# When second expert weights and residual rows go out among the attention stage's value transfers

## The diff under test

The loads of `w2` for experts 0 and 2 are issued behind tile 2's value transfers, once `mixed_values` has run for four tiles; experts 4, 5 and 6 follow one tile later than before, 7 and 1 with tile 6, 3 with tile 7. Experts 1 and 3 wait for `mixed_values` of all eight tiles. The residual rows of tiles 0, 1 and 2 go out behind `values_in` of tiles 5, 6 and 7, and the others at the end, with no load of `w2` among them.

```diff
             def w2_load(e):
-                if e == 4:
+                if e < 4:
+                    sp.wait_ge(S["o_mm"], 4 if e % 2 == 0 else NT)
+                elif e == 4:
                     sp.wait_ge(S["v_mm"], NT)
                 sp.dma_start(w2[:, e * FC * D:(e + 1) * FC * D].rearrange("p (c d) -> p c d", c=FC),
...
             for t in range(2, NT):
                 values_out(t)
                 values_in(t)
+                if t >= 5:
+                    rows_kept(t - 5)
                 w1_load(t)
-                if t < 6:
-                    w2_load(t + 2)
-            sp.wait_ge(S["o_mm"], NT)
-            for t in range(NT):
-                if t < 4:
-                    w2_load(t)
+                for e in ((), (), (0, 2), (4,), (5,), (6,), (7, 1), (3,))[t]:
+                    w2_load(e)
+            for t in range(3, NT):
                 rows_kept(t)
```

## What the kernel has to compute

```python
x1 = _layernorm(x + attn_out, g1, be1)            # residual rows
gate_probs = jax.nn.softmax(x1 @ Wg + bg, axis=-1)
topk_p, topk_i = jax.lax.top_k(gate_probs, K)     # K = 2 of E = 8
topk_p = topk_p / jnp.sum(topk_p, axis=-1, keepdims=True)
comb = jnp.sum(jax.nn.one_hot(topk_i, E) * topk_p[..., None], axis=-2)
h = jax.nn.gelu(jnp.einsum('bsd,edf->bsef', x1, W1) + b1, approximate=False)
y = jnp.einsum('bsef,efd->bsed', h, W2) + b2      # W2: 8 x 1024 x 256
moe_out = jnp.einsum('bse,bsed->bsd', comb, y)
return _layernorm(x1 + moe_out, g2, be2)
```

## The kernel as it stood

| | |
|---|---|
| median of 3 runs (lowest to highest) | 418.62 us (417.0 to 422.36) |
| the profiled execution | 418.27 us, span 416.5 us |
| PE busy | 366.9 us (88%) |
| DVE busy | 224.2 us (54%) |
| ACT, POOL busy | 141.6 us (34%) each |
| chain that ended last | PE 70%; DVE 12%; DMA 7%; SPq 3% |
| granted TensorE clock, 170 to 185 us and 200 to 210 us | 1.00 and 0.50 |
| DMA share, 165 to 175, 195 to 200 and 205 to 210 us | 0.56, 1.05 and 1.01 |

### Its profile

One profiled execution on the slowest core, in us unless ns is written; L12 is line 12 of the kernel. 1 busy time (PEld: TensorE's weight loads), 2 busy tenths in 40 slices (PEclk: granted clock), 3 DMA queues, 4 the chain that ended last, 5 costly groups with the idle time before them and its releaser, 6 DMA issues.

```text
span 416.5 us, 7876 instructions
## 1 busy us (share of the span) xinstructions
PE 366.9 (88%) x2639; PEld 301.0 (72%) x2640; DVE 224.2 (54%) x592; ACT 141.6 (34%) x383; POOL 141.6 (34%) x189
## 2 busy tenths in 40 slices
PE   2899999968889999953579999999999999999990
PEld 2775574556657788731469987799999999999880
DVE  2642258435777878938753786423232423322796
ACT  2265516331434555342115243232232423223200
POOL 5021114145843665441244203214434332220012
PEclk9999999977989999995559999999999999999996
DMA  6956030150535556746921103301111101110612
GB/s 241 368 165 216 2 54 2 25 146 15 133 46 159 137 175 225 221 133 176 367 77 39 52 13 39 53 14 39 38 38 38 37 26 38 38 38 14 206 36 76
DMA packets 59668, 41.13 MB, mean 99 GB/s; under 512 B 35355, under 2 KB 54638, under 8 KB 59638
## 3 DMA queue, kind: packets, MB, share of 16 engines
q1 hardware_dynamic: 57462, 34.98, 28.2%
q0 software_dynamic: 2176, 5.77, 5.4%
HBM read 31.92 MB, written 8.82 MB: 98 GB/s over the span
## 4 chain that ended last, share of the span: by engine, by line
PE 70%; DVE 12%; DMA 7%; SPq 3%; issue 3%; ACT 3%; POOL 1%; DVEq 0%; POOLq 0%; ACTq 0%
PE ps L1134 17%; PE ps L1109 17%; PE ps L850 13%; PE ps L832 5%; PE ps L937 3%; PE ps L1007 3%; DMA values<-wv_a 2%; DMA sq<-mixture_x,slot_tok 2%; PE ps L919 2%; PE ps L926 2%; DMA w<-in_x 2%; SPq L405 1%; PE ps L1093 1%; PE ps L905 1%; PE ps L821 1%
## 5 line engine op out<-in xcount | busy, mean ns | idle before, releaser
L756 ACT ACTIVATE work<-ps,cols 128x128 f32<-128x128 f32 x184 | 49.9, 382 | 103.7 <-PE ps L1109 103.7
L1134 PE MATMUL ps<-w,work 128*128 x368 | 83.6, 380 | 1.3 <-DVE work L1673 1.2
L1134 PEld LDWEIGHTS ps<-w,work 128*128 128x128 f32 x368 | 68.1, 190 | 10.6 <-issue 2.2
L464 POOL TENSOR_TENSOR misc<-misc 128x1 f32<-128x1 f32 (+2 forms) x40 | 27.5, 689 | 78.1 <-DVE misc L1244 36.3
L575 POOL DMA_INDIRECT choices_y<-work,slot_row x21 | 21.0, 1000 | 74.8 <-DVE work L1673 60.0
L1109 PE MATMUL ps<-xgT,work 128*128 128x128 f32 x352 | 41.2, 275 | 0.2 <-issue 0.2
L1109 PEld LDWEIGHTS ps<-xgT,work 128*128 128x128 f32 x352 | 40.8, 192 | 0.7 <-issue 0.3
L1661 DVE COPY xgT<-ps 128x256 f32<-128x256 f32 x23 | 9.7, 424 | 56.4 <-PE ps L1093 56.3
L1109 PE MATMUL ps<-xgT,wqk_a 128*128 128x128 f32 x192 | 38.0, 280 | 1.2 <-DVE wv_a L1640 1.0
L567 POOL DMA_INDIRECT sq<-mixture_x,slot_tok x23 | 23.3, 1011 | 43.4 <-PE ps L1093 34.3
L1109 PE MATMUL ps<-xgT,wv_a 128*128 128x128 f32 x192 | 37.6, 278 | 0.0
(11 more groups left out here) (260 smaller groups left out, 633.7 us busy)
## 6 DMA issues: line engine op xcount, KB each, us to landing
w<-in_L_ffn_W SPq DMA_DIRECT2D x16, 1024.0 KB, 7.7
w<-in_x SPq DMA_DIRECT2D x6, 512.0 KB, 7.5
choices_y<-w SPq DMA_DIRECT2D x1, 2048.0 KB
w<-choices_y SPq DMA_DIRECT2D x8, 256.0 KB, 4.4
values<-wv_a SPq DMA_DIRECT2D x32, 32.0 KB, 3.8
work<-values SPq DMA_DIRECT2D x32, 32.0 KB, 2.4
mixture_x<-x SPq DMA_DIRECT2D x8, 128.0 KB, 7.6
out<-w SPq DMA_DIRECT2D x8, 128.0 KB, 1.7
```

The lines of the kernel that those rows point to most:

```text
L464: pool.tensor_tensor(dst, src, negh[:, 0:n], ALU.pow).then_inc(S[sem], 1)
L756: last = act.activation(gT[u][:, f * P:(f + 1) * P], bank(2 * u + f // 4, f % 4 * P, f % 4 * P + P), ACT.Gelu, bias=cols[:, ds(e * FC + (B ...
L1134: mm = pe.matmul(bank(4, 0, D), gT[u][:, f * P:(f + 1) * P], w2[:, ds(e * (FC * D) + f * D, D)], start=(f == 0), stop=(f == FC - 1))
```

## A guess before measuring

Up to about 216 us the attention stage's own chain, and behind it TensorE, was taken to set the end. +3 us at tile 6, less 0.5 to 1 for the dispatch, gave +2.3 us: 420.9 us, range 416.5 to 425.5.

## Timing with the edit

Change in run time: +1.0%.

| | before | after |
|---|---|---|
| median of 30 runs each (lowest to highest) | 418.16 us (416.64 to 422.36) | 423.11 us (419.41 to 425.26) |
| profiled execution, span | 416.5 us | 421.4 us |

The ratio is 1.0105, with a 95% interval from 1.0085 to 1.0125: the change costs about 4.4 us (0.0105 x 418.16).

A forecast was written before the change was run, and what follows sets the result against it.

The forecast's parts named there:

- the chain hangs on tile 6's value transfer: Attention stage: tile 6's value rows, issued at 172.68 us, hold ScalarE until 178.54 us; a slide there lands 1:1.
- the slide comes from a wait of the queue for mixed_values of tile 3: Queue behind tile 2: expert 0's load waits until 136.6 us; tile 3's values land at about 145, not 139.93 us.
- about 3 us of 5 are left at tile 6, because the queue has hardly any slack: Queue up to tile 6: transfers fill about 12 of 13 us per tile, so about 3 us of delay remain.
- the earlier residual rows give back 0.5 to 1 us: Dispatch: rows some 5 us earlier relieve dispatch(0)'s 5.92 us hold, worth at most about 0.5 to 1 us.
- the sum: Whole kernel: +3 us at tile 6, less 0.5 to 1 for the dispatch, gives +2.3 us.

## Looking back

### Why the prediction's direction was right, and which of its steps were not

The change costs about 4.4 us (ratio 1.0105, 1.0085 to 1.0125), where about 2.3 were forecast. The main cause is one 1 MB weight load more behind tile 2's transfers, two of w2 with one of w1 instead of one and one: the value rows behind it in the same queue land later, tile by tile, and at tile 6 ScalarE waits for them. With that load (expert 2's) moved from there to behind tile 7's transfers and all else of the changed kernel kept, it took 418.16 us, ratio 0.9996 (0.9952 to 1.004); with one such load alone moved forward to that place in the kernel before, 421.2 us, ratio 1.0071 (1.0028 to 1.0114).

- **That the chain hangs on tile 6's value transfer: right.** It was forecast that a slide there is paid 1:1, because ScalarE may not write the next tile's values before they have landed. ScalarE's wait grew from 3.4 to 5.5 us, and on TensorE the distance from attn_v(7), the product that runs while those values are under way, to attn_out(5), the first product held by that wait, grew by 2.15 us for a slide of 2.2. With the load of expert 6, which stands ahead of tile 6's values, moved behind tile 7's, though the slide at tile 3 remained, TensorE's wait there was 0.35 us instead of 4.22 and the kernel took 417.39 us, ratio 0.9998 (0.9969 to 1.0026).

- **That the slide comes from a wait of the queue for mixed_values of tile 3: wrong.** The forecast took the product at 135.72 us for tile 3. It was tile 5's; tiles 0 to 3 had run by then, the last of them here in the timeline of the kernel before:

```profile
110.51 1.16 PE L919 MATMUL ps<-w 128*128 128x128 f32 x8
```

  In the kernel after, the loads of w2 go out at 131.50 us, right behind the w1 load, with no wait. What delays tile 3's values is the queue's content: three loads ahead of them instead of two. That the landing was forecast at 145 us and measured at 144.06 is luck: less the 1.2 us by which the two traces stood apart already, it came 2.9 us later than before, where 5 were forecast, and for another reason. The page "DMA: Bandwidth & Descriptors" of the Trainium skill, section "Queues, rings and completion order", says that on each DMA engine descriptors are consumed in ring order; the trace agrees: tile 3's values landed 10.3 us after the issue of the first load ahead of them when there were two (before, 129.62 to 139.93 us) and 13.2 us after it when there were three (after, 130.83 to 144.06 us).

- **That about 3 us of 5 are left at tile 6, because the queue has hardly any slack: right in kind, both sizes too large.** Measured 2.9 us at tile 3, 1.3 at tile 4, 2.6 at tile 5 and 2.2 at tile 6, so more than half was made up by tile 4 and most of it came back at tile 5; why is not shown. The forecast estimated that a tile's loads and value transfers fill about 12 of its 13 us in the queue; before, tile 6's took 12.0, from the first load at 169.09 us through the landing at 178.55 and the 2.56 us of issuing the transfers back. The residual row ahead of tile 6 is probably part of the 2.2: without the rows the distance from attn_v(7) to attn_out(5) was 6.23 us instead of 7.08, but with the row and one load less it was 5.07 against 4.93 before.

- **That the earlier residual rows give back 0.5 to 1 us: wrong, they give back nothing.** dispatch(0) no longer waits for a transfer, 5.92 us before, but turn_rows(0), which uses its result, stands behind attn_out(7) in TensorE's program and followed it directly both before and after. The changed kernel with the rows sent last took 423.5 us, ratio 1.0103 (1.002 to 1.0186), by four runs no slower than with the rows early.

- **What the sum left out: the clock.** Behind the longer idle time, 4.22 us instead of 2.06, TensorE's granted clock fell from 2.4 to 1.2 GHz, to a mean of 0.78 of full speed in the window from 180 to 185 us, and attn_out(5) took 2.08 instead of 1.13 us. That is 1.4 us of the 3.5 us lost in the profiled execution, and in that of the kernel before with the one load moved forward 2.3 of 3.0. The Trainium skill's page "TensorE: Matmul & The Clock Gate", section "What's actually happening", says that throttled is the default state and activity releases it; the trace agrees, the fall stands behind 4.22 us of idle time.

Corrected, the sum is 2.2 (landing) + 1.4 (clock) - 0 (dispatch) = 3.6 us for the profiled execution (3.5 by the distances, unrounded), where 2.3 were forecast. By the ratio over all runs the loss is 4.4 us. The 0.9 us between were not traced: the clock's part differed among the profiled executions, 1.4 us here and 3.0 us in the kernel with the rows last, whose loads of w2 are the same, so the mean may well be above 1.4 us; that is argued and not shown. Two tries to take the clock's part away alone, with products that nobody reads in the idle time, did not show that it can be won back. Two such products in the kernel before with the one load moved forward kept the clock up (attn_qk(7) 1.96 instead of 3.42 us), and the ratio was still 1.0064 (1.003 to 1.0097), against 1.0071 without them; the landing came later in that trace. With three in the changed kernel the clock fell behind them all the same, and the ratio was 1.0146 (1.0088 to 1.0204). Both ran on another chip, of which there is no trace of the kernel before. So the landing and the load that delays it are shown as the cause; that the clock adds to it is read from the lengths of the products in the traces alone.

### What to carry to other kernels

A bulk load that "has to be fetched anyway" was not free here, because a small transfer behind it in the same queue was waited for; look for the next landing that holds an engine, count the loads ahead of it and ahead of the transfers before it, and keep them few there (one load taken away from ahead of the awaited transfer brought the changed kernel from a ratio of 1.0105 to 0.9998). A transfer wait that is removed gains nothing if the user of its data stands behind something later in program order. And where an idle time of TensorE grows by 2 us in a thinly filled stage, look at the granted clock behind it too: in the traces here the products behind it cost 1.4 to 3.0 us more.

### What was not expected of the hardware

SyncE itself was held up while it issued transfers: the four issues of tile 3's values took 3.85 us behind three loads and 1.73 us behind two (2.68 us in the changed kernel with one load less), and the longest single issue of value rows took 3,783 ns in the kernel after and 627 ns in the kernel before. And the clock's fall behind idle times of similar length was not the same from one execution to the next: behind 3.36 us (the changed kernel with the rows last) it cost 3.0 us, behind 4.22 us (the changed kernel) 1.4 us.
